# The first unit of an iterated attention: own banks, squares on ScalarE, scaling on VectorE, keys and queries ahead of values

**Trace summary.** One profiled execution on the slowest core, in us unless ns is written; L12 is line 12 of the kernel. 1 busy time (PEld: TensorE's weight loads), 2 busy tenths in 40 slices (PEclk: granted clock), 3 DMA queues, 4 the chain that ended last, 5 costly groups with the idle time before them and its releaser, 6 DMA issues.

```text
span 3389.7 us, 74357 instructions
## 1 busy us (share of the span) xinstructions
PE 3143.9 (93%) x25143; PEld 2389.8 (71%) x25143; DVE 2536.8 (75%) x5526; ACT 2428.8 (72%) x7230; POOL 2003.7 (59%) x1931
## 2 busy tenths in 40 slices
PE   6999999988699987999988999999999999999997
PEld 4777777756478866788776777767777766777675
DVE  7888999976856666466457778877877787787776
ACT  6888898864255546536437888888888888888885
POOL 4223322312355545524418888888888888888884
PEclk8999999988799988999999999999999999999999
DMA  3222422200000010110100000000000000000000
GB/s 118 76 73 72 129 81 82 79 17 1 1 1 1 1 38 18 51 31 11 51 13 1 2 2 1 2 1 2 2 2 1 2 2 2 2 2 1 2 2 26
DMA packets 67780, 84.56 MB, mean 25 GB/s; under 512 B 7440, under 2 KB 57552, under 8 KB 67152
## 3 DMA queue, kind: packets, MB, share of 16 engines
q1 hardware_dynamic: 66112, 79.40, 7.4%
q10 hardware_dynamic: 1296, 0.41, 0.1%
HBM read 60.92 MB, written 18.87 MB: 24 GB/s over the span
## 4 chain that ended last, share of the span: by engine, by line
PE 73%; POOL 8%; DVE 7%; ACT 7%; issue 5%; DMA 0%; ACTq 0%; DVEq 0%; POOLq 0%
PE psum L2280 8%; PE psum L2295 8%; PE psum L2270 8%; PE psum L361 6%; PE psum L2318 5%; PE psum L1480 5%; POOL attn_p L2637 4%; PE psum L376 4%; PE psum L345 3%; ACT attn_p L2392 3%; PE psum L1491 2%; PE psum L2227 2%; POOL attn_qf L2631 2%; PE psum L1736 2%; PE psum L1596 2%
## 5 line engine op out<-in xcount | busy, mean ns | idle before, releaser
L2392 ACT ACTIVATE attn_p<-psum,attn_nm 128x256 f32<-128x256 f32 x1536 | 709.6, 478 | 250.0 <-DVE attn_nm L2512 245.6
L2637 POOL TENSOR_TENSOR attn_p<-attn_p,attn_rinv 128x512 f32<-128x512 f32 x768 | 783.5, 1041 | 133.3 <-DVE attn_rinv L2519 133.3
L2512 DVE TENSOR_REDUCE attn_nm<-psum 128x2 f32<-128x512 f32 x768 | 490.9, 680 | 19.9 <-PE psum L2270 19.7
L2295 PE MATMUL psum<-attn_pt,attn_v 128*64 128x256 f32 x3072 | 416.3, 391 | 32.1 <-DVE attn_ql L2531 27.7
L2280 PEld LDWEIGHTS psum<-sb_kept,attn_p 128*128 128x128 f32 x3072 | 328.3, 140 | 164.2 <-issue 91.6
L2280 PE MATMUL psum<-sb_kept,attn_p 128*128 128x128 f32 x3072 | 426.9, 280 | 8.5 <-POOL attn_p L2637 8.5
L521 ACT ACTIVATE sb_a_p<-psum,sb_a_nm 128x256 f32<-128x256 f32 x1024 | 408.3, 503 | 8.1 <-DVE sb_a_nm L451 8.1
L451 DVE TENSOR_REDUCE sb_a_nm<-psum 128x2 f32<-128x512 f32 x512 | 328.7, 684 | 57.7 <-PE psum L351 39.2
L2392 ACT ACTIVATION_READ_ACCUMULATOR attn_p<-psum,attn_nm 128x1 f32 x1536 | 320.2, 208 | 0.0
L2295 PEld LDWEIGHTS psum<-attn_pt,attn_v 128*64 128x64 f32 x3072 | 192.8, 136 | 180.0 <-issue 57.7
L2525 DVE COPY attn_pt<-psum 128x512 f32<-128x512 f32 x384 | 262.7, 684 | 68.4 <-PE psum L2280 64.9
(11 more groups left out here) (437 smaller groups left out, 8110.8 us busy)
## 6 DMA issues: line engine op xcount, KB each, us to landing
sb_a_spread<-a_spilled SPq DMA_DIRECT2D x128, 256.0 KB, 3.0
a_spilled<-sb_a_part_hi SPq DMA_DIRECT2D x64, 128.0 KB
a_spilled<-sb_a_part_lo SPq DMA_DIRECT2D x64, 128.0 KB
sb_gate_up<-in_L_ffn_Wg SPq DMA_DIRECT2D x32, 128.0 KB
sb_gate_up<-in_L_ffn_Wu SPq DMA_DIRECT2D x32, 128.0 KB
sb_down_w<-in_L_ffn_Wd SPq DMA_DIRECT2D x32, 128.0 KB, 2.4
sb_x<-in_L_attn_x SPq DMA_DIRECT2D x4, 512.0 KB, 7.5
out<-sb_x SPq DMA_DIRECT2D x4, 512.0 KB, 3.3
```

The lines of the kernel that those rows point to most:

```text
L2295: mm = pe.matmul(O[half(e), :], V[u % 2][:, kt, h * HD3:(h + 1) * HD3], PTs[p % 2][:, e, kt, :], start=(kt == 0), stop=(kt == TB - 1))
L2392: ins = act.activation(Pr[p % 3][:, e, t, :], S(p, e)[:, t * N:(t + 1) * N], ACT.Exp, bias=nm[:, p % 4, e, t:t + 1], accum_out=rsum[:, p % ...
L2512: dve.tensor_reduce(nm[:, p % 4, e, :], S(p, e).rearrange("p (t n) -> p t n", t=TB), AX.X, ALU.max, negate=True).then_inc(maxed.sem, 1)
L2637: pool.tensor_tensor(P3, P3, spread(rinv[:, p % 4, e, :], N), ALU.mult).then_inc(normed.sem, 1)
```

**Old kernel.**

| what | value |
|---|---|
| median of 3 runs | 3389.95 us (3388.86 to 3391.68) |
| the profiled execution's own time | 3391.01 us |
| its span in the trace | 3389.7 us |
| PE, PEld busy | 3143.9 us (93%), 2389.8 us (71%) |
| DVE, ACT, POOL busy | 2536.8 us (75%), 2428.8 us (72%), 2003.7 us (59%) |
| chain that ended last, by engine | PE 73%, POOL 8%, DVE 7%, ACT 7%, issue 5% |
| mean granted TensorE clock | 0.969 of full speed |

**Computes.**

```python
q, k, v = (_heads(x @ W + b) for W, b in ((Wq, bq), (Wk, bk), (Wv, bv)))
q = _layernorm(q, gamma, beta)          # over the 64 of a head, eps 1e-5
k = _layernorm(k, gamma, beta)
def step(carry, _):
    q_cur, converged = carry
    scores = jnp.einsum('bhqd,bhkd->bhqk', q_cur, k) / 8
    out = jnp.einsum('bhqk,bhkd->bhqd', jax.nn.softmax(scores, axis=-1), v)
    diff = jnp.linalg.norm(out - q_cur)
    return (jnp.where(converged, q_cur, out), converged | (diff < 1e-4)), None
(q_final, _), _ = jax.lax.scan(step, (q, False), None, length=3)
return merged(q_final) @ Wo + bo
```

**Patch.** For unit 0 the six products go to banks 7, 0, 1, 2, 7, 6 and the four turnings to banks 3, 4, 5, 3. ScalarE squares keys and queries (`square_first`), VectorE scales them (`scale_first`), and the order of each engine is written out: biases, sums and scaling of keys and queries first, then the values' biases. The split of the value weights moves from VectorE to GpSimd. The split of the output weights stays on VectorE, at the end of the opening. Units from 1 on keep their steps.

```diff
--- before.py
+++ after.py
@@ -2208,8 +2208,15 @@
         def pe_program():
             def product(u, n):
 
+
                 g, t, b = u % 2, n % 2, u // 2
-                if n == 0 and u:
+                bank = M if u else c.banks[(7, 0, 1, 2, 7, 6)[n]]
+                if u == 0:
+                    if n == 4:
+                        pe.wait_ge(*biased(0))
+                elif n == 0 and u == 1:
+                    pe.wait_ge(*biased(4))
+                elif n == 0:
                     pe.wait_ge(*affine(4 * u - 1))
                 elif n == 1 and u >= 2:
                     pe.wait_ge(*y_kept(STEPS * (u - 2) + 1))
@@ -2224,22 +2231,24 @@
                 if n == 4 and u == 0:
                     pe.wait_ge(*wv_split(0))
                 k, cols, toks = "kqv"[n // 2], slice(g * GW, (g + 1) * GW), slice(t * P, (t + 1) * P)
-                pe.matmul(M, xhi[:, toks], whi[k][:, cols], start=True, stop=False)
-                pe.matmul(M, xhi[:, toks], wlo[k][:, cols], start=False, stop=False)
-                pe.matmul(M, xlo[:, toks], whi[k][:, cols], start=False, stop=True).then_inc(produced.sem, 1)
+                pe.matmul(bank, xhi[:, toks], whi[k][:, cols], start=True, stop=False)
+                pe.matmul(bank, xhi[:, toks], wlo[k][:, cols], start=False, stop=False)
+                pe.matmul(bank, xlo[:, toks], whi[k][:, cols], start=False, stop=True).then_inc(produced.sem, 1)
 
             def turn_p(u, n):
                 pe.wait_ge(*scaled(4 * u + n))
-                if n == 0:
+                bank = M if u else c.banks[(3, 4, 5, 3)[n]]
+                if u == 0:
+                    if n == 3:
+                        pe.wait_ge(*affine(0))
+                elif n == 0:
                     pe.wait_ge(*biased(6 * u + 4))
-                elif n == 2 and u:
+                elif n == 2:
                     pe.wait_ge(*y_kept(STEPS * (u - 1)))
-                elif n == 2:
-                    pe.wait_ge(*biased(5))
                 else:
                     pe.wait_ge(*affine(4 * u + n - 1))
                 for j in range(GP):
-                    mm = pe.transpose(M[:, j * P:(j + 1) * P], wks[n // 2][:, n % 2, j * P:(j + 1) * P], c.ident)
+                    mm = pe.transpose(bank[:, j * P:(j + 1) * P], wks[n // 2][:, n % 2, j * P:(j + 1) * P], c.ident)
                 mm.then_inc(turned_p.sem, 1)
 
             def turns(u, j):
@@ -2319,10 +2328,11 @@
                                        start=(hp + n_ == 0), stop=(hp == GP - 1 and n_ == 2))
                 mm.then_inc(y_made.sem, 1)
 
-            product(0, 0)
-            for j in range(ROUNDS):
-                turns(-1, j)
-                products(-1, j)
+            for n in range(6):
+                product(0, n)
+            for n in range(4):
+                turn_p(0, n)
+            product(1, 0)
             for p in range(NPS + 4):
                 u, j = divmod(p, ROUNDS)
                 if 3 <= p < NPS + 3:
@@ -2371,7 +2381,7 @@
                     act.wait_ge(*summed(4 * u + 2 + t))
                 dst = qf(u, 0)[:, :, t * P:(t + 1) * P] if n >= 2 else kt_[t]
                 gb = (gamma, beta) if n >= 2 else (g8[:, 0:1], b8[:, 0:1])
-                src = M.rearrange("p (j n) -> p j n", n=P)
+                src = (M if u else c.banks[(3, 4, 5, 3)[n]]).rearrange("p (j n) -> p j n", n=P)
                 act.activation(dst, src, ACT.Identity, bias=gb[1], scale=gb[0]).then_inc(affine.sem, 1)
 
             def first_high(u, t):
@@ -2422,8 +2432,16 @@
                 m = qf(u, s)[:, :, :].rearrange("p h n -> p (h n)")
                 act.activation(m, m, ACT.Square, accum_out=moved2[:, s, u:u + 1]).then_inc(diff_squared.sem, 1)
 
-            root(0, 0)
-            root(0, 1)
+            def square_first(n):
+                act.wait_ge(*biased(n))
+                if n >= 2:
+                    act.wait_ge(*summed(n - 2))
+                act.activation(sq[:, n % 2, :], wks[n // 2][:, n % 2, :], ACT.Square).then_inc(squared.sem, 1)
+
+            for n in range(4):
+                square_first(n)
+                if n % 2:
+                    root(0, n // 2)
             lay(0, 0)
             lay(0, 1)
             for t in range(TB):
@@ -2462,7 +2480,8 @@
                 elif n < 4 and u:
                     dve.wait_ge(*turned_p(4 * (u - 1) + n))
                 dst = V[u % 2][:, t, :] if n >= 4 else wks[n // 2][:, t, :]
-                dve.tensor_tensor(dst, M, brow["kqv"[n // 2]][:, g * GW:(g + 1) * GW], ALU.add).then_inc(biased.sem, 1)
+                bank = M if u else c.banks[(7, 0, 1, 2, 7, 6)[n]]
+                dve.tensor_tensor(dst, bank, brow["kqv"[n // 2]][:, g * GW:(g + 1) * GW], ALU.add).then_inc(biased.sem, 1)
 
             def sum_squares(u, n):
                 dve.wait_ge(*squared(4 * u + n))
@@ -2540,10 +2559,11 @@
                     dve.wait_ge(*y_kept(STEPS * (u - 1) + s))
                     dve.tensor_tensor(dst, dst, M[:, 0:N], ALU.add).then_inc(y_kept.sem, 1)
 
-            def split_v():
-                dve.wait_ge(*v_in)
-                own(dve.tensor_copy(whi["v"][:, :], v_raw))
-                dve.tensor_tensor(wlo["v"][:, :], v_raw, whi["v"][:, :].bitcast(F32), ALU.subtract).then_inc(wv_split.sem, 1)
+            def scale_first(n):
+                dve.wait_ge(*refined(n // 2))
+                dve.wait_ge(*squared(n))
+                w3 = wks[n // 2][:, n % 2, :].rearrange("p (h d) -> p h d", d=HD3)
+                dve.tensor_tensor(w3, w3, spread(rs[:, n % 2, :], HD3), ALU.mult).then_inc(scaled.sem, 1)
 
             def split_wo():
                 dve.wait_ge(*wo_in)
@@ -2553,13 +2573,28 @@
                 dve.wait_ge(*wv_split(0))
                 dve.wait_ge(*wo_split(0))
 
-            add_bias(0, 0)
-            for j in range(ROUNDS):
-                background(-1, j)
-                if j == 3:
-                    split_v()
-                elif j == 8:
-                    split_wo()
+            for n in range(2):
+                add_bias(0, n)
+            for n in range(2):
+                sum_squares(0, n)
+            variance(0, 0)
+            for n in (2, 3):
+                add_bias(0, n)
+            newton(0, 0)
+            scale_first(0)
+            scale_first(1)
+            for n in (2, 3):
+                sum_squares(0, n)
+            variance(0, 1)
+            for n in (4, 5):
+                add_bias(0, n)
+            newton(0, 1)
+            scale_first(2)
+            scale_first(3)
+            add_bias(1, 0)
+            split_q(0, 0)
+            split_q(0, 1)
+            split_wo()
             for p in range(NPS + 5):
                 u, j = divmod(p, ROUNDS)
                 if 1 <= p < NPS + 1:
@@ -2607,7 +2642,7 @@
                 pool.wait_ge(*biased(6 * u + n))
                 if n >= 2:
                     pool.wait_ge(*summed(4 * u + n - 2))
-                elif u:
+                else:
                     pool.wait_ge(*k_split(TB * (u - 1) + n))
                 s_ = wks[n // 2][:, n % 2, :]
                 pool.tensor_tensor(sq[:, n % 2, :], s_, s_, ALU.mult).then_inc(squared.sem, 1)
@@ -2635,6 +2670,11 @@
                     pool.wait_ge(*inverted(p))
                 P3 = Pr[p % 3][:, e, :, :]
                 pool.tensor_tensor(P3, P3, spread(rinv[:, p % 4, e, :], N), ALU.mult).then_inc(normed.sem, 1)
+
+            def split_v():
+                pool.wait_ge(*v_in)
+                c.pool_own(pool.tensor_copy(whi["v"][:, :], v_raw))
+                pool.tensor_tensor(wlo["v"][:, :], v_raw, whi["v"][:, :].bitcast(F32), ALU.subtract).then_inc(wv_split.sem, 1)
 
             def split_x(b):
                 if b:
@@ -2656,9 +2696,10 @@
                     split_x(u // 2 + 1)
 
             split_x(0)
-            square(0, 0)
-            for j in range(ROUNDS):
-                background(-1, j)
+            split_v()
+            split_k(0, 0)
+            split_k(0, 1)
+            square(1, 0)
             for p in range(NPS + 1):
                 u, j = divmod(p, ROUNDS)
                 background(u, j)
```

**After the run.** The edit hardly moved the run time (-0.32%).

The changed kernel took 3379.68 us (median of 8, 3378.89 to 3381.28) against 3390.55 us for the kernel before (median of 8, 3388.86 to 3393.28): 10.87 us less, ratio 0.9968 with a 95% interval of 0.9960 to 0.9977, which is 7.8 to 13.6 us less. Predicted were 3380.3 us and 9.7 us less.

A forecast was written before the change was run, and what follows sets the result against it. The opening's serial chain of waits through one bank was taken as the bound: 29.97 us shrinking to 20.3 (17 plus 3 of collisions), 9.7 us reaching the end whole, giving 3380.3 us, range 3376.5 to 3384.5.

The forecast's parts named there:

- the opening is a serial chain whose shortening reaches the end whole: From first product to first scores, 29.97 us without a second path; the 384 rounds behind should pass the shift on whole.
- The length of the new opening: Unit 0's opening: first scores about 20.3 us after the first product instead of 29.97, so 9.7 us earlier.
- 3 us of collisions: In the opening, VectorE waiting beside GpSimd's value and key splits (variance, second Newton step, query scaling): 3 us in all.
- squares cost less on ScalarE: Squares of keys and queries in the opening: 0.6 us on ScalarE where GpSimd took 1.04.
- scaling on VectorE pays: Key and query scalings in the opening: 0.68 us each on VectorE, as its subtraction takes when alone.
- the values' split moved to GpSimd leaves the chain at the price of a collision: In the opening, VectorE's 1.96 us low part leaves; GpSimd's split, an estimated 2.5 us, meets the first variance.
- the output weights' split ahead of the first maxima costs nearly nothing: At the opening's end, the split needs some 2 us, but the first scores take 1.67 us themselves.
- The rival, that VectorE becomes the bottleneck and eats the gain: VectorE's scaling, waits and output weights' split keep the opening as long; time stays 3390 us; within 0.2% had chance 0.14.

**Why the prediction was right, and where its steps were off.**

**The main cause.** The time fell by 10.87 us (interval 7.8 to 13.6). The two traces show 9.69 us of it, and 9.29 of these come from the opening of the iterated attention, in which the engines of the kernel before wait for each other through one PSUM bank: between the first product and the first maxima it went from 31.66 to 22.37 us. The remaining 1.2 us lie within the scatter of the runs. The banks are the necessary part: put alone into the kernel before they gave 4.86 us of the 9.29, and with them taken out of the changed kernel all the rest together gave 1.22 us. The new order, with the split of the value weights on GpSimd, gave 3.15 us on top of the banks, the move of squares and scaling 1.28 us more.

**That the opening is a serial chain whose shortening reaches the end whole: right.** From the first maxima to the last score matmul both kernels took nearly the same time (1566.88 and 1566.45 us).

**The length of the new opening, 20.3 us from the first product to the first scores: right, 19.87 us, but by two errors that cancel.** Without collisions the forecast had 17 us and 3 us of collisions. VectorE's timeline in the changed kernel shows more collisions, about 3.7 us on the chain:

```profile
1762.53 1.63 DVE L2493 TENSOR_SCALAR attn_var<-attn_ss 128x16 f32<-128x16 f32 x1
...
1769.89 0.56 DVE L2498 TENSOR_TENSOR attn_newton<-attn_newton,attn_rs 128x16 f32<-128x16 f32 x1
...
1770.69 2.65 DVE L2566 TENSOR_TENSOR attn_wq<-attn_wq,attn_rs 128x512 f32<-128x512 f32 x2
...
1776.43 2.13 DVE L2508 TENSOR_TENSOR attn_ql<-attn_qf,attn_qh 128x512 fp32r<-128x512 f32 x2
```

The undisturbed lengths are 0.17, 0.17, 1.29 and an estimated 1.29 us (the first two and a scaling pair stand so at places where GpSimd is idle; one such subtraction took 0.68 us). Of the scaling pair only the first one is on the chain, with 1.65 us instead of 0.65: TensorE was still turning its result when the second one ended. So the excess on the chain is 1.46 + 0.39 + 1.00 + 0.84 = 3.69 us where the forecast had 3. The rest of the opening is then 19.87 - 3.69 = 16.2 us and not 17. That the sum came out within 0.5 us is in part luck.

**TensorE's clock, for which the forecast names no term.** In both kernels TensorE was granted the lower of its two clock levels (1.2 GHz, 0.50 in the rows) for much of the opening. The same window of the kernel before and then of the changed one (window, us, then busy us of PE, PEld, DVE, ACT, POOL, the granted TensorE clock, DMA):

```profile
1774.00:1778.00 4.00, 2.17 (x8) 1.42 (x7) 0.00 (x0) 1.86 (x4) 1.87 (x2) 0.50 0.00 0
```

```profile
1774.00:1778.00 4.00, 1.79 (x6) 0.97 (x4) 2.17 (x3) 2.23 (x4) 1.87 (x2) 0.50 0.00 0
```

In the kernel before, a product took 0.98 us at 1762.98 us, at the full clock, and 1.66 us at 1777.21 us, at the lower one. Four transposes took 1.10 us at the lower clock, and 0.66 us at the full one (in the changed kernel with the value weights' split back on VectorE); the product right behind them took 1.30 us at the lower clock in the changed kernel and 0.71 us at the full one in that run. The chain of the kernel before holds three products and four such turnings at the lower clock, that of the changed kernel two turnings and one product. From these lengths I estimate that the lower clock cost the first opening 3.8 us and the second 1.4 us, so that some 2.4 of the 9.29 us are slow TensorE work that left the chain. No run changed the clock alone.

**That squares cost less on ScalarE: right, and more was in it than their length.** ScalarE takes 0.64 us for one, GpSimd 1.04 us. With the squares back on GpSimd the opening was 2.20 us longer, because GpSimd then reached its low part of the value weights and the queries' squares while VectorE stood at its Newton step, whose three small operations took 3.2 us in all instead of about 0.5. The first variance, 0.25 instead of 1.63 us, gave part of that back.

**That scaling on VectorE pays, 0.68 against 1.04 us each: wrong.** With the scaling back on GpSimd the opening was 0.43 us shorter, not longer, and the kernel took 3379.18 us, not to be told apart from 3379.68. With the squares on GpSimd too, the scaling there made the opening 0.92 us shorter. The price of one instruction was right where VectorE ran undisturbed, but the pair of query scalings met GpSimd's split of the keys and took 2.65 us, and all four stood in the order of the engine that already set the pace.

**That the values' split moved to GpSimd leaves the chain at the price of a collision: right, with no net gain.** With the split back on VectorE the opening was 22.44 us against 22.37. This is a balance: VectorE paid 1.9 us for the split and 0.85 us more in its last subtractions, the variance no longer waited (0.17 instead of 1.63 us), the queries' scalings took 1.71 instead of 2.65 us, and TensorE did the turnings and the product behind them at the full clock instead of half of it.

**That the output weights' split ahead of the first maxima costs nearly nothing: off by 0.8 us.** From the first scores to the first maxima it was 1.69 us before and 2.50 us after: behind the split, which ended at 1780.43 us, VectorE still had the next unit's sum of squares, 0.69 us. The rounds behind were 0.43 us shorter in every kernel with the new order; whether this is the same time coming back is not shown.

**The rival, that VectorE becomes the bottleneck and eats the gain:** its condition came true, its size did not. VectorE is busy 13.14 of the 16 us from 1758 to 1774 us (10.37 before) and holds most of the chain, and the opening was still 9.29 us shorter. The rows of this window, of the kernel before and then of the changed one (window, us, then busy us of PE, PEld, DVE, ACT, POOL, the granted TensorE clock, DMA):

```profile
1758.00:1774.00 16.00, 6.44 (x19) 3.48 (x19) 10.37 (x16) 1.09 (x4) 8.15 (x7) 0.73 0.21 66
```

```profile
1758.00:1774.00 16.00, 8.84 (x33) 6.48 (x34) 13.14 (x22) 5.71 (x12) 8.02 (x7) 0.82 0.21 66
```

**What to carry to other kernels.**

A pipeline's opening that reuses the background steps of its steady state also inherits their sharing (one bank, one relay), though all banks are free at that time: give it buffers of its own first, then write its order out by its own chain, since here the new order gave 3.15 us with the banks while order and engines without them gave 1.22 us. Here moving an instruction to the engine that is faster at it paid where that engine was not the one that set the pace, and not where it was: the squares moved to idle ScalarE gave 2.20 us, the scaling moved to the busy VectorE lost 0.43 us. Read the granted clock beside such a comparison: an experiment that seemed to show no effect had TensorE at the full clock where the other kernel had half of it. Measure such a change between two events inside the trace; the start of this stage moved by up to 2.3 us between executions, a quarter of the effect's size.

**What the runs showed of the hardware.**

VectorE and GpSimd exclude each other by whole instructions for some operations. Operations of 16 elements per partition, 0.17 us when alone, took 1.63 us (the variance, beside GpSimd's 2.34 us subtraction, and it ended when that did), and 1.25, 0.97 and 0.97 us (the Newton step with the squares back on GpSimd: the first beside the same subtraction, the others beside a square each). The sums of squares and the biases from PSUM were not held up: two sums took 1.29 us at 1761.21 us, with GpSimd's cast and subtraction running, and two biases 1.27 us at 1762.95 us beside the subtraction, in the run with the squares on GpSimd. GpSimd's timeline in the changed kernel, to be laid beside VectorE's variance at 1762.53 us:

```profile
1760.66 1.04 POOL L2676 CAST attn_whi_v<-attn_yT 128x1024 fp32r<-128x1024 f32 x1 [2.06 <-DMA attn_yT<-in_L_attn_Wv]
1761.79 2.34 POOL L2677 TENSOR_TENSOR attn_wlo_v<-attn_yT,attn_whi_v 128x1024 fp32r<-128x1024 f32 x1
```

The Trainium skill, "SBUF — State Buffer", section "Who interferes with whom", says that a VectorE instruction in a two-port mode or with two SBUF inputs and a GpSimd instruction that reads SBUF shut each other out for the whole of the first one, and that a reduction never does. By that rule, the trace agrees: the subtraction ends at 1764.13 us and the variance at 1764.16 us, while the two sums ran at their 0.6 us each. GpSimd waits as well: its second cast of the keys, 0.61 us when alone, took 1.07 us in the changed kernel, and it began while VectorE was scaling the queries:

```profile
1771.72 1.07 POOL L2661 CAST attn_kh<-attn_sq 128x512 fp32r<-128x512 f32 x1
```

In these runs moving work from one of the two to the other mostly changed who waited.
